# Ratio attention with one head's keys in four pieces, a two-body loop on TensorE, and values two turns behind the numerators

## The chip, the cores and the metric

The kernel runs on one core of one Trainium2 chip. The metric is device time in microseconds (us): 4883.2 us, the median of three runs (4881.33, 4883.20 and 4885.29). A core has five engines that run side by side and meet only at semaphores: TensorE (PE, with its weight loads shown as PEld), VectorE (DVE), ScalarE (ACT), GpSimd (POOL) and SyncE (SP, which issues the DMAs here).

## What is computed

The first of the reference's two parts is a "ratio attention" over 4096 tokens, 16 heads of 16 channels. The second part, two layers of windowed attention and a gated MLP, is not touched by the change and stands here only as a name.

```python
q = jax.nn.elu(q) + 1
k = jax.nn.elu(k) + 1
rot_q, rot_k = apply_rope(q), apply_rope(k)
attn_num = jnp.einsum('bhid,bhjd->bhij', rot_q, rot_k)
attn_denom = jnp.einsum('bhid,bhjd->bhij', q, k)
attn_weights = attn_num / attn_denom          # no softmax: a plain quotient
out = jnp.einsum('bhij,bhjd->bhid', attn_weights, v)
out = out.transpose(0, 2, 1, 3).reshape(B, N, D) @ w_out + b_out
# then: modulation, windowed attention and gated MLP, twice
```

For each head the quotient is a 4096 x 4096 matrix, and it is formed element by element.

## The kernel before

`project_qkv` makes q, k (plain and rotated, each split into three bf16 parts that add up to the fp32 value) and v. The parts go to HBM. `ratio_attention` follows, then `close_attention`, two times `window_attention` and `gated_mlp`.

**How the ratio attention is tiled.** A **body** is one head and one chunk of 512 queries: 16 heads x 8 chunks = 128 bodies. In a body the 4096 keys are 32 **tiles** of 128, paired into 16 **units**, and grouped into eight **quads** of four tiles. The work of a body is:

- PE, denominators (`den`, into `ps_d`): one unit each, eight small matmuls of 32 columns on four column groups. PSUM holds two units (`u % 2`).
- ACT (`rsqrt`): 1/sqrt|x| of a unit from `ps_d` into the ring `y` of eight units.
- ACT or POOL (`square`): the unit of `y` squared, which makes the reciprocal. ACT squares the units in `ACT_SQ`, POOL the other eleven.
- PE, numerators (`numerator`, into `ps_n`): one tile each, four small matmuls; three PSUM slots (`NRING`), so a numerator waits for the product three tiles earlier.
- DVE: numerator times reciprocal, one tile each, into the ring `wt` of `WRING` tiles.
- PE, values (`values`): a quad of `wt` tiles against `v_pair`, in fp32, summed into `ps_o` over the body. `v_pair` holds the values of two heads.
- DVE (`copy_out`): the finished `ps_o` of the last body, copied to `osb` ahead of tile `COPY_AT`; SP stores it. The first values of a body, which overwrite `ps_o`, wait for that copy (`out_copied`).

**What sets the order.** Each engine's instructions stand in the order in which they are written. On PE the function `body` writes, for each quad, N D N N D N V: N is a numerator, D a denominator unit that is `AHEAD` = 3 units ahead of the quad, V the values of the quad before this one. The denominators at the end of a body belong to the next body. A denominator waits for the `rsqrt` two units earlier. PE's loops are: over eight pairs of heads (`h2`), in it the two heads written out (`par`), in each a loop of three turns over two bodies and then two more bodies written out. So the code of one turn of the outer loop is eight bodies long.

**Loads.** All of a head's keys lie in `kf` and `kr` (plain, rotated), twice, so that the next head's are loaded while this one's are used; `load_k` issues 12 DMAs of 16 rows at the head's first numerator, and PE waits for all of them (`k_loaded`). A chunk of queries is loaded with 12 DMAs of 16 rows by `load_q`. Once in 16 bodies POOL copies the values of the next two heads to `v_pair`, just before its square of unit `STAGE_AT`; the values of the new pair wait for it (`v_staged`).

Of the kernel before, what the change touches and what calls it, by code (L numbers as in the profile page):

```python
# [9 lines left out]
BF16 = mybir.dt.bfloat16  # L10
ds = bass.ds

P = 128
N, D = 4096, 256
DH = D // P
# [39 lines left out]
PROJECT = ("c_loaded ident_loaded x_loaded0 x_loaded1 wmod_loaded wmod_rest_loaded bout_loaded mean_loaded eps_loaded w_loaded b_loaded swap_loaded tab_loaded0 tab_loaded1 "  # L55
# [39 lines left out]
def project_qkv(nc, a, c, s, later, xT, v_all, parts):  # L95


    with ExitStack() as t:
# [47 lines left out]
        @block.sync  # L146
        def _(sp):
            def load_x(i):
                if there(i):
                    if i >= 2:  # L150
                        sp.wait_ge(s["x_turned"], i - 1)
                    sp.dma_start(xn[:, i % 2], x_rows[i]).then_inc(s[f"x_loaded{i % 2}"], 16)

            def load_tables(i):
                if there(i):
                    if i >= 2:
                        sp.wait_ge(s["sin_done"], (i - 1) * QK)
                        sp.wait_ge(s["cos_done"], (i - 1) * 2)
                    sp.dma_start(cos[:, i % 2], a["k_cos"][:, i * CH:(i + 1) * CH]).then_inc(s[f"tab_loaded{i % 2}"], 16)
                    sp.dma_start(sin[:, i % 2], a["k_sin"][:, i * CH:(i + 1) * CH]).then_inc(s[f"tab_loaded{i % 2}"], 16)  # L160

            def store(i, n, kind):
                sp.wait_ge(s[f"part{n + 1}_{NAME[kind]}"], 2 * i + 2)
                sp.dma_start(parts[n][kind * QK:(kind + 1) * QK, :, i * CH:(i + 1) * CH].rearrange("m p n -> p m n"),
                             (p1, p2, p3)[n][:, kind]).then_inc(s[f"stored{n + 1}_{NAME[kind]}"], 16)
# [6 lines left out]
            sp.dma_start(c.eps[:], a["k_eps"]).then_inc(s["eps_loaded"], 16)  # L172
# [3 lines left out]
            sp.dma_start(swap[:], a["k_swap"]).then_inc(s["swap_loaded"], 16)  # L176
# [69 lines left out]
        def _(pe):  # L246
# [83 lines left out]
            pe.wait_ge(s["mean_loaded"], 16)  # L330
# [5 lines left out]
            pe.wait_ge(s["w_loaded"], 16)  # L336
# [12 lines left out]
            pe.wait_ge(s["swap_loaded"], 16)  # L349
# [4 lines left out]
        def _(act):  # L354
# [81 lines left out]
            act.wait_ge(s["eps_loaded"], 16)  # L436
# [140 lines left out]
def ratio_attention(nc, a, v_all, parts, groups_out):  # L577
# [3 lines left out]
    with ExitStack() as t:  # L581
# [7 lines left out]
        kf = sb("kf", [KROWS, 2, N], BF16)  # L589
        qr = sb("qr", [KROWS, 2, CH], BF16)  # L590
        kr = sb("kr", [KROWS, 2, N], BF16)
# [7 lines left out]
        k_loaded = sem("k_loaded")  # L599
# [9 lines left out]
        LOADS = 16 * 2 * len(QPART)  # L609
        COLS = P // GROUPS  # L610

        RS0, W0, AV0, STORED0 = 2, 2 * YRING, WRING - GROUPS, 16 * GROUPS + ONE
# [15 lines left out]
        def _(sp):  # L628
            def load(dst, order, qk, row, col, n, done):
                for f in range(2):  # L630
                    for g, part in enumerate(order):
                        rows = parts[part][2 * (2 * f + qk):2 * (2 * f + qk) + 2].rearrange("m p n -> (m p) n")
                        sp.dma_start(dst[f][g * E:(g + 1) * E, :], rows[ds(row, E), ds(col, n)]).then_inc(done, 16)

            def load_k(h, par):
                load((kf[:, par], kr[:, par]), KPART, 1, sp.snap(h * E), 0, N, k_loaded)

            def load_q(h, col, slot):
                load((qf[:, slot], qr[:, slot]), QPART, 0, h, col, CH, q_loaded[slot])
# [11 lines left out]

            def head(h, par, more):
                row = sp.snap(h * E)
                if more:
                    sp.wait_ge(num_done, h * (NC * TILES) + 1)
                    sp.wait_ge(k_loaded, h * LOADS + LOADS)
                    load_k(h + 1, 1 - par)
# [5 lines left out]
                for slot in range(2):  # L663
                    n = sp.snap(h * NC + (NC - 2 + slot))
                    if more:
                        next_q(n, slot, sp.snap(h * E + E), slot * CH)
                    elif slot == 0:

                        sp.wait_ge(num_done, n * TILES + TILES)
                        sp.wait_ge(q_loaded[0], BODIES // 2 * LOADS)  # L670
                        sp.sem_inc(q_loaded[0], LOADS)
                        sp.wait_ge(k_loaded, H * LOADS)
                        sp.sem_inc(k_loaded, LOADS)
                    store(n, row, par, (NC - 2 + slot) * CH)

            load_q(0, 0, 0)
            load_k(0, 0)
# [33 lines left out]
        def _(pe):  # L711
# [6 lines left out]
            def den(par, slot, u):  # L718
                for j in (0, 1):
                    mm = by_columns(ps_d[:, u % 2, j, :], kf[:, par], (2 * u + j) * P, qf[:, slot])  # L720
                mm.then_inc(den_done, 1)

            def numerator(nt, par, slot, tile):
                pe.wait_ge(w_ready, nt + (bank_before(tile) + 1 + W0))
                by_columns(ps_n[:, tile % NRING, :], kr[:, par], tile * P, qr[:, slot]).then_inc(num_done, 1)
# [7 lines left out]
            def body(h, i2, par, slot, last):  # L733

                n = pe.snap(h * NC + i2 * 2 + slot)
                nt = pe.snap(n * TILES)
                nu = pe.snap(n * UNITS)
                par_nx, slot_nx = (1 - par if last else par), 1 - slot

                def ahead(u):  # L740
                    if u == UNITS:
                        pe.wait_ge(q_loaded[slot_nx], ((n + 1) // 2) * LOADS + LOADS)
                        if last:
                            pe.wait_ge(k_loaded, (h + 1) * LOADS + LOADS)
                    pe.wait_ge(rsqrt_done, nu + (u - 1 + RS0))
                    if u < UNITS:
                        den(par, slot, u)
                    else:
                        den(par_nx, slot_nx, u - UNITS)
# [18 lines left out]
            pe.wait_ge(k_loaded, LOADS)  # L768
# [3 lines left out]
            for u in range(AHEAD):  # L772
                if u >= 2:
                    pe.wait_ge(rsqrt_done, u - 1 + RS0)
                den(0, 0, u)
            with pe.Fori(0, H // 2) as h2:
                for par in range(2):
                    h = pe.snap(h2 * 2 + par)
                    with pe.Fori(0, NC // 2 - 1) as i2:
                        for slot in range(2):  # L780
                            body(h, i2, par, slot, False)
                    for slot in range(2):
# [938 lines left out]
def build(nc, a, out):  # L1721
    parts = [nc.dram_tensor(f"qk_part{n}", [4 * DH, P, N], BF16, kind="Internal").ap() for n in range(NPART)]
# [78 lines left out]
```

## Time and profile before

| what | us |
|---|---|
| median of three runs | 4883.2 |
| the profiled execution's own time | 4879.12 |
| its span, first to last instruction | 4877.3 |
| span's part before the ratio attention's first matmul | 263.6 |
| ratio attention, first matmul to last output copy | 2779.4 |

Engines over the whole span: PE 94% busy, DVE 78%, ACT 71%, POOL 65%. These shares average over stages with different limits; only the ratio attention is touched by the change in more than a line, and it takes 57% of the span. A busy PE means little by itself, since the ends of matmuls are modelled: the start times of its groups in the timeline tell its pace better. In the timeline view equal instructions that follow each other are merged into one row, with the count at its end; a row's second column is then the time from the first one's start to the last one's end.

### The profile page before, as it was taken

The page shows a single profiled execution, that of the slowest core. Times are in us where ns is not written, and L with a number is a line of the kernel's source. Part 1 is how long each engine was busy: PE and PEld are TensorE (multiplying, and loading weights), DVE is VectorE, ACT ScalarE, POOL GpSimd, SP SyncE. Part 2 cuts the span into 40 slices and gives each one's busy share as a digit, 9 for nine tenths or more (in the row PEclk, how much of TensorE's full clock was granted, in tenths as well). Part 3 has the DMA queues.
Part 4 walks back from the last instruction along what each step waited for, and adds up shares of the span by engine and source line. Part 5 has one row for each costly group of instructions (what it writes and reads, how often), then busy time and mean ns, then how long its engine had stood idle before and what let it go on. Part 6 is the DMA issues. An engine that isn't in the chain of part 4 may idle for free. (4 is left out here: it accounts for less than half of the span.)

```text
span 4877.3 us, 146762 instructions
## 1 busy us (share of the span) xinstructions
PE 4565.6 (94%) x49548; PEld 2192.2 (45%) x49548; DVE 3791.8 (78%) x5638; ACT 3444.5 (71%) x4607; POOL 3152.6 (65%) x2078
## 2 busy tenths in 40 slices
PE   7689999999999999999999999589998998999899
PEld 4333333333333333333333333257775436667543
DVE  6879999999999999999999999566664326776433
ACT  5579989899899899899899898145554224555422
POOL 5789999999999999999999999122221002222110
PEclk9889999999999999999999999799999999999999
DMA  4421011011101101110110100400000000000000
GB/s 139 160 41 29 16 30 28 18 28 29 31 15 29 31 15 29 30 28 17 29 30 17 28 18 14 157 26 4 4 4 18 0 0 27 4 4 4 1 13 22
DMA packets 147335, 142.19 MB, mean 29 GB/s; under 512 B 62937, under 2 KB 123521, under 8 KB 144001
## 3 DMA queue, kind: packets, MB, share of 16 engines
q1 hardware_dynamic: 147072, 138.35, 12.1%
q8 instruction: 207, 3.39, 0.3%
q14 instruction: 56, 0.45, 0.0%
HBM read 92.05 MB, written 46.14 MB: 28 GB/s over the span
## 5 line engine op out<-in xcount | busy, mean ns | idle before, releaser
L696 POOL TENSOR_TENSOR y<-y 128x1024 f32<-128x1024 f32 x1408 | 2632.6, 1895 | 146.3 <-ACT y L796 146.2
L832 DVE TENSOR_TENSOR wt<-ps_n,y 128x512 f32<-128x512 f32 x4096 | 2538.0, 684 | 203.2 <-PE ps_n L714 83.9
L796 ACT ACTIVATE y<-ps_d 128x1024 f32<-128x1024 f32 x2048 | 1998.7, 1024 | 254.4 <-PE ps_d L714 237.4
L714 PE MATMUL ps_n<-qr,kr 96*32 96x512 bf16 x16384 | 1435.4, 381 | 24.1 <-issue 23.9
L714 PE MATMUL ps_d<-qf,kf 96*32 96x512 bf16 x16408 | 1250.3, 380 | 6.7 <-ACT y L796 0.4
L730 PE MATMUL ps_o<-wt,v_pair 128*32 128x512 f32 x8200 | 1071.2, 596 | 6.5 <-DVE osb L820 0.8
L714 PEld LDWEIGHTS ps_n<-qr,kr 96*32 96x32 bf16 x16384 | 431.1, 94 | 871.5 <-DVE wt L832 607.3
L714 PEld LDWEIGHTS ps_d<-qf,kf 96*32 96x32 bf16 x16408 | 427.1, 96 | 621.5 <-issue 276.2
L804 ACT ACTIVATE y<-y 128x1024 f32<-128x1024 f32 x640 | 673.9, 1053 | 0.0
L1318 ACT ACTIVATE wa_pr<-wa_sm,wa_mn 128x256 f32<-128x256 f32 x512 | 255.2, 500 | 324.4 <-DVE wa_mn L1401 324.4
L1145 POOL TENSOR_TENSOR wa_u<-wa_u,wa_vs 128x256 f32<-128x256 f32 x64 | 46.8, 731 | 660.1 <-DVE wa_vs L1369 660.1
L1188 PE MATMUL wa_ps_p<-w_qkv_l,wa_hst 128*128 128x512 f32 x768 | 370.1, 619 | 15.0 <-POOL wa_hst L1131 15.0
L730 PEld LDWEIGHTS ps_o<-wt,v_pair 128*32 128x32 f32 x8200 | 241.1, 111 | 202.2 <-DVE osb L820 63.0
L1690 DVE SCALAR_TENSOR_TENSOR mlp_hm<-mlp_ps_a,b,mlp_ge 128x512 f32<-128x512 f32 x96 | 72.0, 750 | 322.7 <-PE mlp_ps_a L1573 314.7
L1651 ACT ACTIVATE mlp_ge<-mlp_ps_g,b 128x512 f32<-128x512 f32 x96 | 66.0, 688 | 337.9 <-PE mlp_ps_g L1573 337.9
L1526 POOL TENSOR_TENSOR mlp_sqsum<-mlp_sq 128x512 f32<-128x512 f32 x16 | 20.3, 1268 | 372.9 <-ACT mlp_sq L1628 372.9
L1229 PEld LDWEIGHTS wa_ps_ov<-wa_vv,wa_pT 128*128 128x128 f32 x2048 | 243.3, 192 | 30.8 <-issue 30.8
L1229 PE MATMUL wa_ps_ov<-wa_vv,wa_pT 128*128 (+1 forms) x2048 | 242.8, 272 | 1.1 <-issue 1.1
L1188 PEld LDWEIGHTS wa_ps_p<-w_qkv_l,wa_hst 128*128 128x128 f32 x768 | 138.1, 193 | 185.6 <-issue 185.6
L1573 PE MATMUL mlp_ps_g<-mlp_hn,w 128*128 128x512 f32 (+1 forms) x384 | 186.2, 608 | 7.5 <-DVE mlp_hn L1681 7.5
L1325 ACT ACTIVATE wa_pT<-wa_ps_t 128x1024 f32<-128x1024 f32 x128 | 131.2, 1025 | 86.4 <-PE wa_ps_t L1215 86.4
L1396 DVE TENSOR_TENSOR wa_sm<-wa_ps_sc,wa_masks 128x1024 f32<-128x1024 f32 x128 | 156.2, 1220 | 44.3 <-PE wa_ps_sc L1206 44.3
(155 smaller groups left out, 4075.9 us busy)
## 6 DMA issues: line engine op xcount, KB each, us to landing
qk_part<-p SPq DMA_DIRECT2D x48, 512.0 KB, 3.4
value_groups<-osb SPq DMA_DIRECT2D x512, 32.0 KB, 1.6
og<-value_groups SPq DMA_DIRECT2D x32, 512.0 KB, 7.6
qf<-qk_part SPq DMA_DIRECT2D x768, 16.0 KB, 1.6
qr<-qk_part SPq DMA_DIRECT2D x768, 16.0 KB, 1.6
kf<-qk_part SPq DMA_DIRECT2D x96, 128.0 KB, 4.6
kr<-qk_part SPq DMA_DIRECT2D x96, 128.0 KB, 7.4
xn<-in_L_attn_x SPq DMA_DIRECT2D x8, 512.0 KB, 4.8
```

What stands on the lines that cost most here:

```text
L696: nc.gpsimd.tensor_tensor(y[:, r], y[:, r], y[:, r], ALU.mult).then_inc(sq_pool, 1)
L714: mm = nc.tensor.matmul(out[COLS * g:COLS * (g + 1)], stationary[:, at + COLS * g:at + COLS * (g + 1)], moving, start=True, stop=True)
L730: nc.tensor.matmul(ps_o[32 * g:32 * g + 32, :], v_pair[:, tile, :], wt[:, tile % WRING, :], start=(quad == 0), stop=(quad == QUADS - 1)).t ...
L796: nc.scalar.activation(y[:, u % YRING], ps_d[:, u % 2], ACT.Abs_reciprocal_sqrt).then_inc(rsqrt_done, 1)
L804: nc.scalar.activation(y[:, q % YRING], y[:, q % YRING], ACT.Square).then_inc(sq_act, 1)
L832: nc.vector.tensor_tensor(wt[:, tile % WRING, :], ps_n[:, tile % NRING, :], y[:, u % YRING, tile % 2, :], ALU.mult).then_inc(w_ready, 1)
L1188: mm = nc.tensor.matmul(ps_p[:, n, :], hst[:, par, k, :], w[:, k, n * INNER:(n + 1) * INNER], start=(k == 0), stop=(k == DH - 1))
L1229: mm = nc.tensor.matmul(ps_o[:, h // 2, (h % 2) * FD:(h % 2 + 1) * FD], pT[:, g, r * 2 + xx, slot, :], vv[:, ds(at[slot] + h * FD, FD)], s ...
L1318: nc.scalar.activation(pr[:, g, hh, :], sm[:, g, hh, :], ACT.Exp, bias=mn[:, g, hh:hh + 1], scale=-1.0, accum_out=den[:, par, h:h + 1]).th ...
L1325: nc.scalar.activation(pT[:, g].rearrange("p h s n -> p (h s n)"), ps_t[:].rearrange("p a n -> p (a n)"), ACT.Copy)\
L1396: nc.vector.tensor_tensor(sm[:, g].rearrange("p (r x) n -> p r x n", r=2), ps_s[:].rearrange("p r (x n) -> p r x n", x=2), bcast(bcast(mas ...
L1573: return nc.tensor.matmul((ps_g if n else ps_a)[at:at + size, x % 2, :], w1[:, k, n * HID + lo:n * HID + lo + size], hn[:, par, k, :], sta ...
```

## The change

- Queue and order on PE: a quad is now N N D N D N V, `AHEAD` is 4, and V is the values of the quad two back (`VLAG` = 2). `wt` has 16 slots in place of 8.
- PE's loops: one loop of 64 turns over two bodies, in place of the outer loop over pairs of heads with its inner loops. Its turn is 690 instructions of the built program, an inner loop's turn before was 680.
- `kf` and `kr` hold one head, in four pieces of 1024 keys, each with a semaphore of its own. A piece of the next head is loaded when the numerators of the head's last body have passed it, and the denominators wait at the first unit of each piece.
- A load of queries or of a piece of keys is 6 DMAs, of 48, 32 and 16 rows for the plain and for the rotated part, in place of 12 of 16 rows. The three HBM tensors of parts become one.
- `copy_out` stands ahead of tile 8 in place of 5, the staging of `v_pair` ahead of POOL's unit 7 in place of 5, and ACT squares units 2, 4, 8, 12 and 14 in place of 1, 4, 7, 10 and 13.
- In `project_qkv` the loads of `eps` and `swap` signal semaphores that others already use: PE's first mean waits for `eps` too, and its first use of `w_qkv` for `swap` too.

PE, one quad inside a body. `ps_n` is a numerator, `ps_d` a denominator unit, `ps_o` the values; REGISTER_ALU computes the count for a wait. Before:

```order
L714 MATMUL ps_n<-qr,kr 32x512 x4
L745 REGISTER_ALU
L714 MATMUL ps_d<-qf,kf 32x512 x8
L724 REGISTER_ALU
L714 MATMUL ps_n<-qr,kr 32x512 x4
L724 REGISTER_ALU
L714 MATMUL ps_n<-qr,kr 32x512 x4
L745 REGISTER_ALU
L714 MATMUL ps_d<-qf,kf 32x512 x8
L724 REGISTER_ALU
L714 MATMUL ps_n<-qr,kr 32x512 x4
L730 MATMUL ps_o<-wt,v_pair 32x512 x4
```

And the same quad in the changed kernel:

```order
L730 MATMUL ps_n<-qr,kr 32x512 x4
L742 REGISTER_ALU
L730 MATMUL ps_n<-qr,kr 32x512 x4
L758 REGISTER_ALU
L730 MATMUL ps_d<-qf,kf 32x512 x8
L742 REGISTER_ALU
L730 MATMUL ps_n<-qr,kr 32x512 x4
L758 REGISTER_ALU
L730 MATMUL ps_d<-qf,kf 32x512 x8
L742 REGISTER_ALU
L730 MATMUL ps_n<-qr,kr 32x512 x4
L748 MATMUL ps_o<-wt,v_pair 32x512 x4
```

The first denominator unit moved behind the second numerator; the number of matmuls in a quad is the same.

DVE, around the output copy, with the semaphores that each row waits for. Before, ahead of the second tile of quad 1 (tile 5):

```order
L832 TENSOR_TENSOR wt<-ps_n,y 128x512 [waits av_done,sq_pool]
L818 REGISTER_ALU
L819 ISA [waits av_done]
L820 COPY osb<-ps_o 128x512 [waits out_stored]
L827 REGISTER_ALU
L832 TENSOR_TENSOR wt<-ps_n,y 128x512 [waits av_done,num_done]
```

And in the changed kernel, ahead of the first tile of quad 2 (tile 8):

```order
L842 TENSOR_TENSOR wt<-ps_n,y 128x512 [waits av_done,num_done]
L828 REGISTER_ALU
L829 ISA [waits av_done]
L830 COPY osb<-ps_o 128x512 [waits out_stored]
L837 REGISTER_ALU
L628 REGISTER_ALU [waits num_done]
L842 TENSOR_TENSOR wt<-ps_n,y 128x512 [waits av_done,sq_act]
```

The copy moved three tiles later, and PE's values that wait for it moved a whole quad later.

SP, the load of the next head's keys. Before it stands at the head's start, 12 DMAs of 16 rows of all 4096 keys:

```order
L656 ISA [waits num_done]
L633 ISA [waits k_loaded]
L633 DMA kf<-qk_part 16x4096 x6
L633 ISA
L633 DMA kr<-qk_part 16x4096 x6
L658 UNCONDITIONAL_BRANCH
```

In the changed kernel it stands at the head's end, behind the store of the last but one body; this is the first of four pieces:

```order
L655 DMA value_groups<-osb 16x512
L664 ISA
L641 ISA [waits num_done]
L641 DMA kf<-qk_parts 48x1x1024
L641 ISA
L641 DMA kf<-qk_parts 32x1x1024
L641 ISA
L641 DMA kf<-qk_parts 16x1024
L641 ISA
L641 DMA kr<-qk_parts 48x1x1024
```

The load moved from 8 bodies ahead of its use to about one body ahead of it.

The diff, cut to its core:

```diff
-WRING = 8
+WRING = 16
+VLAG = 2
 NRING = 3
-AHEAD = 3
+AHEAD = 4
+PIECES = 4
-COPY_AT = 5
-STAGE_AT = 5
-ACT_SQ = (1, 4, 7, 10, 13)
+COPY_AT = 8
+STAGE_AT = 7
+ACT_SQ = (2, 4, 8, 12, 14)
...
-            pe.wait_ge(s["mean_loaded"], 16)
+            pe.wait_ge(s["mean_loaded"], 32)
-            pe.wait_ge(s["w_loaded"], 16)
+            pe.wait_ge(s["w_loaded"], 32)
...
             def load(dst, order, qk, row, col, n, done):
                 for f in range(2):
-                    for g, part in enumerate(order):
-                        rows = parts[part][2 * (2 * f + qk):2 * (2 * f + qk) + 2].rearrange("m p n -> (m p) n")
-                        sp.dma_start(dst[f][g * E:(g + 1) * E, :], rows[ds(row, E), ds(col, n)]).then_inc(done, 16)
+                    rows = parts[:, 2 * (2 * f + qk):2 * (2 * f + qk) + 2].rearrange("t m p n -> t (m p) n")
+                    at = 0
+                    for k, group in enumerate((3, 2, 1)):
+                        if order is QPART:
+                            src = rows[0:group, ds(row, E), ds(col, n)]
+                        else:
+                            src = rows[k:k + 1, ds(row, E), ds(col, n)].broadcast_to([group, E, n])
+                        sp.dma_start(dst[f][at:at + group * E, :], src).then_inc(done, 16)
+                        at += group * E
...
+            def next_k(h, row, p):
+                used = sp.snap(h * (NC * TILES) + ((NC - 1) * TILES + (p + 1) * (TILES // PIECES)))
+                sp.wait_ge(num_done, used)
+                load_k(row, p)
...
-            def den(par, slot, u):
+            def den(slot, u, k_ready):
+                if u % KUNITS == 0:
+                    pe.wait_ge(k_loaded[u // KUNITS], k_ready)
...
                 for quad in range(QUADS):
                     tile, u = GROUPS * quad, 2 * quad + AHEAD
-                    numerator(nt, par, slot, tile)
+                    numerator(nt, slot, tile)
+                    numerator(nt, slot, tile + 1)
                     ahead(u)
-                    numerator(nt, par, slot, tile + 1)
-                    numerator(nt, par, slot, tile + 2)
+                    numerator(nt, slot, tile + 2)
                     ahead(u + 1)
-                    numerator(nt, par, slot, tile + 3)
-
-                    pe.wait_ge(w_ready, nt + (tile + W0))
-                    if quad == 1:
+                    numerator(nt, slot, tile + 3)
+
+                    pe.wait_ge(w_ready, nt + (tile - GROUPS + W0))
+                    if quad == VLAG:
                         pe.wait_ge(v_staged, n // PAIR + 1)
                         pe.wait_ge(out_copied, n + 1)
-                    values((quad - 1) % QUADS)
+                    values((quad - VLAG) % QUADS)
...
-            with pe.Fori(0, H // 2) as h2:
-                for par in range(2):
-                    h = pe.snap(h2 * 2 + par)
-                    with pe.Fori(0, NC // 2 - 1) as i2:
-                        for slot in range(2):
-                            body(h, i2, par, slot, False)
-                    for slot in range(2):
-                        body(h, NC // 2 - 1, par, slot, slot == 1)
+            with pe.Fori(0, BODIES // 2) as i:
+                for slot in range(2):
+                    body(i, slot)
             pe.wait_ge(w_ready, BODIES * TILES + W0)
+            values(QUADS - 2)
             values(QUADS - 1)
```

## Rows read from the trace of the kernel before

**Rows 1.** Windows, ratio attention: length, busy us by engine (count), PE clock, DMA share, GB/s

```profile
263.60:3043.00 2779.40, 2741.67 (x41000) 1082.81 (x41000) 2604.01 (x4225) 2538.09 (x2688) 2640.84 (x1416) 0.99 0.13 25
```

**Rows 2.** Timeline, DVE: start us, us, engine line op out<-in xcount [idle before <-releaser]

```profile
274.23 0.68 DVE L820 COPY osb<-ps_o 128x512 f32<-128x512 f32 x1
...
1202.09 0.68 DVE L820 COPY osb<-ps_o 128x512 f32<-128x512 f32 x1
...
1223.43 0.68 DVE L820 COPY osb<-ps_o 128x512 f32<-128x512 f32 x1
1224.03 1.28 DVE L832 TENSOR_TENSOR wt<-ps_n,y 128x512 f32<-128x512 f32 x2
...
3023.51 0.68 DVE L820 COPY osb<-ps_o 128x512 f32<-128x512 f32 x1
```

**Rows 3.** Timeline, PE, inside the body that starts near 1199 us

```profile
1202.39 0.39 PE L714 MATMUL ps_n<-qr,kr 96*32 96x512 bf16 x4
1202.82 1.06 PE L730 MATMUL ps_o<-wt,v_pair 128*32 128x512 f32 x8
...
1206.35 0.39 PE L714 MATMUL ps_n<-qr,kr 96*32 96x512 bf16 x4
...
1207.00 0.60 PE L714 MATMUL ps_n<-qr,kr 96*32 96x512 bf16 x8
...
1208.08 1.03 PE L730 MATMUL ps_o<-wt,v_pair 128*32 128x512 f32 x8
1208.94 0.39 PE L714 MATMUL ps_n<-qr,kr 96*32 96x512 bf16 x4
1209.16 0.60 PE L714 MATMUL ps_d<-qf,kf 96*32 96x512 bf16 x8
...
1212.18 0.60 PE L714 MATMUL ps_n<-qr,kr 96*32 96x512 bf16 x8
1212.83 0.61 PE L714 MATMUL ps_d<-qf,kf 96*32 96x512 bf16 x8
```

**Rows 4.** Timeline, ACT and POOL, same body

```profile
1203.70 2.90 ACT L796 ACTIVATE y<-ps_d 128x1024 f32<-128x1024 f32 x3
1206.50 1.05 ACT L804 ACTIVATE y<-y 128x1024 f32<-128x1024 f32 x1
...
1209.89 1.03 ACT L796 ACTIVATE y<-ps_d 128x1024 f32<-128x1024 f32 x1 [0.51 <-PE ps_d L714]
...
1211.00 13.06 POOL L696 TENSOR_TENSOR y<-y 128x1024 f32<-128x1024 f32 x7 [0.56 <-ACT y L796]
```

**Rows 5.** Waits, ratio attention: engine line <- waited for: us, times, longest us

```profile
PE ps_n L714 <- issue: 23.9, 7, 4.0
```

**Rows 6.** Timeline, PE and POOL, where a new pair of heads begins

```profile
611.20 1.03 PE L730 MATMUL ps_o<-wt,v_pair 128*32 128x512 f32 x8
615.35 0.40 PE L714 MATMUL ps_n<-qr,kr 96*32 96x512 bf16 x4 [3.11 <-issue]
...
619.32 1.04 POOL L703 COPY v_pair<-v_all 128x1024 f32 x1
```

**Rows 7.** Timeline, the ratio attention's start: SP's issues, POOL's clearing, PE's first matmul

```profile
244.13 2.67 SPq L633 DMA_DIRECT2D qf<-qk_part  x6
...
244.13 3.51 POOL L689 MEMSET wt<- 128x4096 f32 x1 [3.45 <-POOLq L98]
...
263.60 1.94 PE L771 MATMUL ps_o<-wt,v_pair 128*32 128x512 f32 x8 [32.95 <-DMA kr<-qk_part]
```

**Rows 8.** Timeline, SP: a store and the key load behind it

```profile
446.67 1.88 SPq L645 DMA_DIRECT2D value_groups<-osb  x4
449.23 2.99 SPq L633 DMA_DIRECT2D kf<-qk_part  x6
```

**Rows 9.** Windows over a key load, and over the next stage's loads `og<-value_groups`

```profile
450.70:462.60 11.90, 11.85 (x184) 4.59 (x172) 11.25 (x20) 10.94 (x12) 11.34 (x7) 1.00 0.99 134
...
3052.00:3058.00 6.00, 0.00 (x0) 0.00 (x0) 0.95 (x1) 0.00 (x0) 0.91 (x1) 0.50 1.00 358
```

More of the change, by code:

```diff
@@ L171, in _ @@
             sp.dma_start(c.mean_w[:], a["k_mean"]).then_inc(s["mean_loaded"], 16)
-            sp.dma_start(c.eps[:], a["k_eps"]).then_inc(s["eps_loaded"], 16)
+            sp.dma_start(c.eps[:], a["k_eps"]).then_inc(s["mean_loaded"], 16)
             sp.dma_start(w[:], a["L0_attn_w_qkv"].rearrange("(h p) n -> p h n", p=P)).then_inc(s["w_loaded"], 16)
@@ L175, in _ @@
             sp.dma_start(bv[:], a["L0_attn_b_qkv"][2 * D:3 * D].partition_broadcast(P)).then_inc(s["b_loaded"], 16)
-            sp.dma_start(swap[:], a["k_swap"]).then_inc(s["swap_loaded"], 16)
+            sp.dma_start(swap[:], a["k_swap"]).then_inc(s["w_loaded"], 16)
             load_tables(0)
@@ L348, in _ @@
             pe.wait_ge(s["bias_kept"], 2)
-            pe.wait_ge(s["swap_loaded"], 16)
             for i in range(0, NC + 1):
@@ L435, in _ @@
             square(0)
-            act.wait_ge(s["eps_loaded"], 16)
+            act.wait_ge(s["mean_loaded"], 32)
             logarithm(0)
@@ L598, in ratio_attention @@
         ps_o = t.enter_context(nc.psum_tensor("ps_o", [P, CH], F32))
-        k_loaded = sem("k_loaded")
+        k_loaded = [sem(f"k_loaded{p}") for p in range(PIECES)]
         q_loaded = [sem("q_loaded0"), sem("q_loaded1")]
@@ L630, in load, with load_k, load_q @@
                 for f in range(2):
-                    for g, part in enumerate(order):
-                        rows = parts[part][2 * (2 * f + qk):2 * (2 * f + qk) + 2].rearrange("m p n -> (m p) n")
-                        sp.dma_start(dst[f][g * E:(g + 1) * E, :], rows[ds(row, E), ds(col, n)]).then_inc(done, 16)
[L635 to L639, printed above, removed]
+                    rows = parts[:, 2 * (2 * f + qk):2 * (2 * f + qk) + 2].rearrange("t m p n -> t (m p) n")
[7 more added lines that the diff above has]
+                        at += group * E
+            def load_k(row, p):
+                at = p * KCOLS
+                load((kf[:, at:at + KCOLS], kr[:, at:at + KCOLS]), KPART, 1, row, at, KCOLS, k_loaded[p])
+            def load_q(row, col, slot):
+                load((qf[:, slot], qr[:, slot]), QPART, 0, row, col, CH, q_loaded[slot])
             def store(n, row, par, col):
@@ L662, in head @@
                         store(n, row, par, sp.snap(i * (2 * CH) + slot * CH))
-                for slot in range(2):
[L664 to L674, printed above, removed]
+                six, seven = sp.snap(h * NC + (NC - 2)), sp.snap(h * NC + (NC - 1))
+                if more:
+                    nxt = sp.snap(h * E + E)
+                    next_q(six, 0, nxt, 0)
+                    store(six, row, par, (NC - 2) * CH)
+                    for p in range(PIECES):
+                        next_k(h, nxt, p)
+                    next_q(seven, 1, nxt, CH)
+                else:
+                    sp.wait_ge(q_loaded[0], BODIES // 2 * LOADS)
+                    sp.sem_inc(q_loaded[0], LOADS)
+                    sp.wait_ge(k_loaded[0], H * LOADS)
+                    sp.sem_inc(k_loaded[0], LOADS)
+                    store(six, row, par, (NC - 2) * CH)
+                store(seven, row, par, (NC - 1) * CH)
             load_q(0, 0, 0)
-            load_k(0, 0)
+            for p in range(PIECES):
+                load_k(0, p)
             load_q(0, CH, 1)
@@ L731, in values, with body @@
                                      start=(quad == 0), stop=(quad == QUADS - 1)).then_inc(av_done, 1)
-            def body(h, i2, par, slot, last):
-                n = pe.snap(h * NC + i2 * 2 + slot)
+            def body(i, slot):
+                n = pe.snap(i * 2 + slot)
                 nt = pe.snap(n * TILES)
                 nu = pe.snap(n * UNITS)
-                par_nx, slot_nx = (1 - par if last else par), 1 - slot
+                k_ready = pe.snap((n // NC) * LOADS + LOADS)
                 def ahead(u):
[L741 to L744, printed above, removed]
@@ L745, in ahead @@
                     pe.wait_ge(rsqrt_done, nu + (u - 1 + RS0))
                     if u < UNITS:
-                        den(par, slot, u)
+                        den(slot, u, k_ready)
                     else:
-                        den(par_nx, slot_nx, u - UNITS)
+                        if u == UNITS:
+                            pe.wait_ge(q_loaded[1 - slot], (i + slot) * LOADS + LOADS)
+                        den(1 - slot, u - UNITS, ((n + 1) // NC) * LOADS + LOADS)
                 for quad in range(QUADS):
@@ L774, in _ @@
                     pe.wait_ge(rsqrt_done, u - 1 + RS0)
-                den(0, 0, u)
-            with pe.Fori(0, H // 2) as h2:
-                for par in range(2):
-                    h = pe.snap(h2 * 2 + par)
-                    with pe.Fori(0, NC // 2 - 1) as i2:
-                        for slot in range(2):
-                            body(h, i2, par, slot, False)
-                    for slot in range(2):
-                        body(h, NC // 2 - 1, par, slot, slot == 1)
+                den(0, u, LOADS)
+            with pe.Fori(0, BODIES // 2) as i:
+                for slot in range(2):
+                    body(i, slot)
             pe.wait_ge(w_ready, BODIES * TILES + W0)
+            values(QUADS - 2)
             values(QUADS - 1)
@@ L1721, in build @@
 def build(nc, a, out):
-    parts = [nc.dram_tensor(f"qk_part{n}", [4 * DH, P, N], BF16, kind="Internal").ap() for n in range(NPART)]
+    parts = nc.dram_tensor("qk_parts", [NPART, 4 * DH, P, N], BF16, kind="Internal").ap()
     groups = nc.dram_tensor("value_groups", [GROUPS, D, N], F32, kind="Internal").ap()
```

25 lines of the change are left out of this document (11 added, 14 removed).

## The prediction

> **What bounds the kernel now.** Only the ratio attention is changed in more than a line, so the first view is the one by stretch: 2779.4 of the 4877.3 us, PE's clock at full speed (0.99), and DVE, ACT and POOL all busy for 91 to 95% of it [rows 1]. Four engines that full mean that shares don't name the bound; the pace has to be read from start times. DVE's output copy comes once in a body, so two copies in a row give the body: 1202.09 and 1223.43, that is 21.34 us. From the first copy to the last but one there are 127 bodies and 2749.28 us; 127 x 21.34 = 2710.2, so 39.1 us lie elsewhere, at seven places [rows 2, 5].
>
> Next, what PE needs in a body. Where it runs without a gap a quad takes 2.59 us (numerators at 1206.35 and 1208.94): N 0.22, D 0.43, V 0.86 [rows 3]. Eight quads are 20.72, so PE loses 0.62 us a body. Two places carry most of it. V of quad 1 could start at 1202.39 + 0.22 = 1202.61 and starts at 1202.82, since the output copy ends at 1202.77 [rows 2, 3]: 0.21. And a D starts at 1212.83 where the two numerators from 1212.18 end their turn at 1212.61 [rows 3]: 0.22, waiting for the reciprocal root of the unit that holds its PSUM bank. The rest is in steps under 0.1.
>
> The seven other places are the starts of a pair of heads. V ends its turn at 611.20 + 0.86 = 612.06, the next N starts at 615.35: 3.3 us in which PE waits for nothing but its own instructions ("issue"; seven times) [rows 5, 6]. They come where the outer loop jumps back over eight bodies of code. The inner loop jumps back over two bodies, twice in a head, and the body stays 21.34 there. At the same places POOL's copy of the values delays PE by about its own 1.04 us [rows 6].
>
> So PE's order of work bounds the stage, at 97% of its own pace, with all others close behind.
>
> **Sum, part by part.** It is made against the profiled execution's 4879.1 us; the median shown is 4.1 us above, which is added at the end.
>
> *The body's order: -50 us.* I lay out one quad of the new order from the old durations, time 0 at its N0. PE: N0 0, N1 0.22, D 0.43, N2 0.86, D' 1.08, N3 1.51, V 1.72, next quad 2.59.
> - DVE starts a product 0.60 after its N at the earliest and makes one each 0.60 [rows 2]; the old order gives the same 0.60 from N to product where DVE waits. Products start at 0.60, 1.20, 1.80, 2.40, and DVE is free at 3.00, 0.19 before the next quad's first product. N3 needs N0's product out of its slot: 0.60 + 0.68 and a small wake-up is 1.34, before 1.51. No loss.
> - The copy now stands before quad 2. The last V of the old body starts at 1.72 in quad 1 and is over about 2.9, when DVE is nearly free (3.00), so the copy hardly waits. It takes 0.60 [rows 2]; product N0 of quad 2 starts 0.41 late, and N3 of that quad, needing its slot, goes at 1.74 in place of 1.51: **0.23 us lost**. The first V that waits for the copy stands at 1.72 + 0.23 of quad 2, 0.6 us after the copy's end, so the old 0.21 is gone.
> - ACT: a unit's D at 0.43 reaches ACT 0.73 later (1209.16 to 1209.89 [rows 3, 4]), at 1.16; a root takes 0.94 and a square 0.95 [rows 4]. D' of the next quad needs the root that starts about 2.1 to be over (3.15); it stands at 3.67. Quads with a square run over by 0.2 us, two in a row by 0.4; still in time. The old 0.22 is gone.
> - POOL: 11 squares at (13.06 - 1.90) / 6 = 1.86 are 20.5 us [rows 4], under any body of 20.72 or more. It starts 1.11 after the root's start (1209.89 to 1211.00 [rows 4]). With units 0, 1, 3, 5, 6, 7, 9, 10, 11, 13, 15, the worst queue is before unit 11, which waits 1.5 us and is ready 0.3 us before its product. AHEAD = 4 gives D about 0.9 to 1.5 us more lead than before, and that is what makes room here. No loss.
>
> New body 20.72 + 0.23 = 20.95, 0.39 less; 128 times, 50 us. Bounds: 20.72 (-79 us) and 21.34 (nothing).
>
> *The outer loop: -31 us.* PE's new loop jumps back 63 times over two bodies, 690 instructions where the inner loop has 680, and that jump shows no cost now. The stall of 3.3 us and more at seven places goes. The staging of values stays: POOL reaches unit 7 about 7.1 us into the body, copies for 1.04, and the first V of the pair, due at 7.1, starts about 1.1 late. 39.1 - 7 x 1.1 = 31.
>
> *The start: -9.5 us.* SP starts at 244.13, and PE at 263.60, when all 24 loads of queries and keys are in [rows 7]. Now PE needs 6 DMAs of queries (2.7 us of issue), and 6 of the first piece: issued by 249.6, landed between 252 (the piece is a quarter of what a key load moves, at 134 GB/s 2.9 us [rows 9]) and 255. POOL's clearing of `wt` doubles to 7.0 us and ends at 251 [rows 7], `v_pair` about 1 us later, so it hides. I take 254. *The end: +1.5 us*, for one more V (0.86) with nothing behind it and a denominator unit that nobody uses (0.43).
>
> *Keys in one buffer: +19 us.* Here lies a new wait, and what queues behind it on PE is everything. In the head's last body (time 0 at its start) SP stores the last but one body after the copy, at about 6.4; four issues of 0.47 and the gap behind them [rows 8] put the first piece's issue at 8.6, and data flows 1.5 us later (449.23 to 450.7 [rows 8, 9]), at 10.1. PE needs the pieces at D of quad 6 of this body, 16.2, and then every two quads: 21.4, 26.5, 31.9. The last tile of each piece is used before that, at about 5, 10, 15 and 20 us. How long a piece takes, no row shows, as no transfer here takes rows in three groups. Low bound: all 16 queues share each, at the 134 GB/s of the old key load: 2.9 us a piece, always in time, 0. High bound: the built transfer's source is 3 (or 2) groups of 16 rows, and one queue takes one group. Then the busiest queue carries 2 x (32 + 32 + 2) KB = 135 kB of each piece; a queue moves 358 / 16 = 22.4 GB/s of rows of this size [rows 9], so 6.0 us. The four are in at 16.4, 22.4, 28.4 and 34.4, and PE is 2.5 us late at the end: 15 x 2.5 = 38 us. I take the middle, 19.
>
> The Trainium skill (DMA: Bandwidth & Descriptors, section "Why a DMA increments its semaphore by 16 and not by 1") says that a transfer runs on the largest number of engines up to 16 that divides the slowest dimension of both its sides; by it the transfer of 48 rows gets three and that of 32 two. That is the high bound; the sum would be 19 us higher, 4832. The trace agrees so far as it can: transfers of 16 rows fill all 16 queues (share 0.99 [rows 9]).
>
> *Free edits.* The waits for `eps` and `swap` come long after both landed; nothing is queued behind them. The 12 DMA issues fewer per body free only SP, which is idle.
>
> Sum: 4879.1 - 50 - 31 - 9.5 + 1.5 + 19 = 4809; with the 4.1 us of the median, **4813 us**.
>
> **Rivals.**
> 1. *POOL becomes the bound.* Its 20.5 us are 98% of the new body; if it wakes late once or twice a body, as it now does (0.56 at 1211.00 [rows 4]), the body is 21.1 to 21.3. For it: 0.3 us of margin at unit 11. Against it: the longer lead. At 21.2, +32 us: 4845. Chance 0.22.
> 2. *No new waits at all.* Pieces in time, and the copy's 0.23 lost in slack: 4813 - 19 - 29 = 4765. For it: the low bounds above. With pieces in time alone, 4794. Chance 0.15 for 4760 to 4785.
> 3. *One queue for each group of 16 rows*, the high bound as it stands: 2.5 us at each of 15 heads, 4813 + 19 = 4832. For it: the built transfer's shape. Chance 0.20 for 4825 to 4840.
> 4. *Slower: keys come late.* PE stops once a head until the pieces drain through two or three queues. It decides above -89 = 15 x 5.9 us a head: four pieces done by 31.9 + 5.9, 6.9 us each, so below 19.6 GB/s a queue. For it: in the old key load each of the 16 queues gives only 134 / 16 = 8.4 GB/s [rows 9], into 16 rows. At 15 GB/s (9.0 us a piece) the fourth is in at 46.1, 14.2 us a head, 213 us: 5007. Against it: the 22.4 of a queue that writes elsewhere, and three queues that write to different rows. Chance 0.10.
> 5. *The loop doesn't stay.* If ten more instructions make the jump back as dear as the outer one, 63 x 3.3 = 208 us: 5002. Chance 0.02.
>
> **How the numbers follow.** The forecast (4785 to 4825: pieces between their bounds, body near 20.95) has 0.31, rival 1 0.22, rival 2 0.15, rival 3 0.20, rival 4 0.10, rival 5 0.02. A range for 8 in 10 leaves out rivals 4 and 5, the far end of rival 1 and that of rival 2: 4768 to 4858. Measurement can tell about 0.2% (10 us) from no change. The forecast and rivals 1 to 3 are faster by more; the part of rival 4 near its deciding point is within it: faster 0.86, same 0.03, slower 0.11.
>
> **What would show it.** The body between two output copies: 20.95 (rival 1: 21.2, and POOL without a gap; rival 2: 20.72). V of quad 2 not waiting for the copy, and one N3 in that quad 0.2 late. No "issue" wait of 3 us at pairs of heads. PE's first matmul near 254. At 15 head changes the copies' distance shows the pieces' lateness: 0 to 2.5 us more than a body. I am wrong if the body stays at 21.3, or if the heads' change costs over 5 us.

## The result and the profile after

The changed kernel takes **4854.7 us** (median of five runs, 4851.8 to 4859.2) against 4881.7 us for the kernel before, measured anew with it (median of five, 4873.3 to 4885.3). The ratio is 0.9947, 95% interval 0.9932 to 0.9961: faster by 27 us, where 70 were forecast. The time lies inside the range, close to its upper end. The profiled execution took 4855.0 us, span 4853.1, so the two profiles differ by 24.1 us.

The last output copy comes 22.3 us earlier (3020.44, before 3042.72), so nearly all of the gain is in the ratio attention. DVE's output copies again give the body; this is DVE's timeline of the changed kernel (columns as in [rows 2]):

```profile
268.63 0.69 DVE L830 COPY osb<-ps_o 128x512 f32<-128x512 f32 x1
...
1192.99 0.69 DVE L830 COPY osb<-ps_o 128x512 f32<-128x512 f32 x1
...
1214.34 0.69 DVE L830 COPY osb<-ps_o 128x512 f32<-128x512 f32 x1
1214.95 2.47 DVE L842 TENSOR_TENSOR wt<-ps_n,y 128x512 f32<-128x512 f32 x4
...
1235.68 0.69 DVE L830 COPY osb<-ps_o 128x512 f32<-128x512 f32 x1
...
3020.44 0.69 DVE L830 COPY osb<-ps_o 128x512 f32<-128x512 f32 x1 [2.12 <-PE ps_o L748]
```

1192.99 to 1214.34 is 21.35 us, and the next is 21.34: **the body didn't change at all**. The last copy but one is at 3002.43, so 127 bodies take 2733.80 us, and 2733.80 - 127 x 21.35 = 22.4 us lie outside the body's pace; before it was 39.1. That makes -15.5 us between the first and the last copy but one (+1.3 of the body, -16.7 of what lies outside it). The first copy is 5.6 us earlier though it stands three tiles later in the body, and the last body's distance is 1.2 us shorter; together the four parts make the 22.3 us.

That the pace stayed doesn't mean that the work stayed. PE's timeline shows, in order, the start, three waits at one change of heads, the quad of an output copy, and a body's first quad:

```profile
251.66 1.93 PE L785 MATMUL ps_o<-wt,v_pair 128*32 128x512 f32 x8 [21.43 <-POOL v_pair L706]
256.09 1.90 PE L730 MATMUL ps_d<-qf,kf 96*32 96x512 bf16 x16 [2.50 <-DMA kr<-qk_parts]
...
430.11 0.62 PE L730 MATMUL ps_d<-qf,kf 96*32 96x512 bf16 x8 [0.53 <-DMA kr<-qk_parts]
441.29 0.61 PE L730 MATMUL ps_d<-qf,kf 96*32 96x512 bf16 x8 [0.25 <-DMA kr<-qk_parts]
446.93 0.61 PE L730 MATMUL ps_d<-qf,kf 96*32 96x512 bf16 x8 [0.28 <-DMA kr<-qk_parts]
...
1213.92 0.61 PE L730 MATMUL ps_n<-qr,kr 96*32 96x512 bf16 x8
1214.35 0.61 PE L730 MATMUL ps_d<-qf,kf 96*32 96x512 bf16 x8
1214.78 0.39 PE L730 MATMUL ps_n<-qr,kr 96*32 96x512 bf16 x4
1214.99 0.61 PE L730 MATMUL ps_d<-qf,kf 96*32 96x512 bf16 x8
1215.68 0.40 PE L730 MATMUL ps_n<-qr,kr 96*32 96x512 bf16 x4
...
1228.87 1.04 PE L748 MATMUL ps_o<-wt,v_pair 128*32 128x512 f32 x8
1229.73 0.95 PE L730 MATMUL ps_n<-qr,kr 96*32 96x512 bf16 x8
1230.51 0.61 PE L730 MATMUL ps_d<-qf,kf 96*32 96x512 bf16 x8
```

Where nothing waits, two numerators (x8) take 0.43 us of PE's turn: 1213.92 to 1214.35. Two places are longer.
- The quad of the copy: D' starts at 1214.99 and ends its turn at 1215.42, and N3 starts at 1215.68, **0.26 us** late. Its slot waits for the product that stands behind the copy.
- A body's first quad: the two numerators of 1229.73 hold the row until 1230.51, 0.78 in place of 0.43, **0.35 us** late, since the second can't start before its weights are loaded at 1230.28.

The weight loads of these two numerators (PEld) show what they waited for, DVE's product that frees the slot:

```profile
1215.68 0.10 PEld L730 LDWEIGHTS ps_n<-qr,kr 96*32 96x32 bf16 x4 [0.57 <-DVE wt L842]
...
1230.28 0.10 PEld L730 LDWEIGHTS ps_n<-qr,kr 96*32 96x32 bf16 x4 [0.49 <-DVE wt L842]
```

The old gaps of 0.21 and 0.22 [rows 3] aren't there any more. 20.72 + 0.26 + 0.35 = 21.33: the new body is as long as the old one by coincidence, with two new waits in place of two old ones and of the small steps beside them. The gap at a body's start has its cause in the ring of PSUM slots. `NRING` is 3, a body has 32 tiles, and 32 is no multiple of 3; each body starts again with slot 0. Inside a body a numerator finds its slot after three tiles, but tile 1 of a body takes the slot of tile 31, only two tiles back. (Tile 0 takes the slot of tile 30, two back as well, but the 0.86 us of values stand ahead of it.) In the old order a denominator (0.43) stood ahead of tile 1; N N asks for the slot that much sooner, and DVE hasn't made the product yet. Experiments 1 and 3 test this.

What PE waits for between 263 and 2900 us (waited for: us in total, times, longest):

```profile
PE ps_d L730 <- DMA kr<-qk_parts: 9.7, 23, 1.4
PE ps_n L730 <- DVE wt L842: 7.9, 51, 0.2
PE ps_o L748 <- POOL v_pair L719: 4.3, 8, 0.6
```

The "issue" wait of [rows 5] is gone. What stays is the wait for keys at the ends of heads (23 times) and, at pairs, the one for the staging of values. A reader who goes by this view alone misses the body's two waits: the profile counts only 7.9 us against `wt`, though 0.26 + 0.35 in 128 bodies are 78. Waits of a numerator are mostly put down to its weight load, and the idle time of weight loads (718.5 us against `wt` in the same stretch) is mostly hidden behind other work. The start times show the loss.

### The profile page after: what moved, and what is told of

Same layout as the page of the kernel before. It is cut to its first block and busy times, and to the rows that moved or that the text cites. A ratio compares the mean times of both kernels' runs of the same rounds, so it can differ in the third digit from the quotient of the medians.

```text
span 4853.1 us, 146728 instructions
## 1 busy us (share of the span) xinstructions
PE 4539.9 (94%) x49564; PEld 2276.8 (47%) x49564; DVE 3796.4 (78%) x5638; ACT 3450.3 (71%) x4607; POOL 3144.5 (65%) x2078
## 5 line engine op out<-in xcount | busy, mean ns | idle before, releaser
L730 PE MATMUL ps_n<-qr,kr 96*32 96x512 bf16 x16384 | 1473.2, 380 | 28.3 <-DVE wt L842 8.3
L730 PEld LDWEIGHTS ps_n<-qr,kr 96*32 96x32 bf16 x16384 | 456.0, 95 | 1010.8 <-DVE wt L842 750.8
L730 PEld LDWEIGHTS ps_d<-qf,kf 96*32 96x32 bf16 x16416 | 456.6, 96 | 423.0 <-ACT y L806 36.2
L748 PEld LDWEIGHTS ps_o<-wt,v_pair 128*32 128x32 f32 x8208 | 257.6, 111 | 163.5 <-issue 9.1
```

The costliest lines, as they stand in the source:

```text
L730: mm = nc.tensor.matmul(out[COLS * g:COLS * (g + 1)], stationary[:, at + COLS * g:at + COLS * (g + 1)], moving, start=True, stop=True)
L748: nc.tensor.matmul(ps_o[32 * g:32 * g + 32, :], v_pair[:, tile, :], wt[:, tile % WRING, :], start=(quad == 0), stop=(quad == QUADS - 1)).t ...
```

## Experiments

The first four kernels ask where the body's forecast 0.39 us went and what the loop's jump costs. Theory F (the first quad; the expectations call it R, for the ring): 0.35 is lost at tile 1, 0.26 at the copy, and both can be had back separately. Theory P, a rival (the prediction's first): POOL's 20.5 us of squares hold the body at 21.3, and moving waits on PE gains nothing.

**1. Only the first quad in the old order** (all of the change otherwise kept):

```diff
                     numerator(nt, slot, tile)
+                    if quad == 0:
+                        ahead(u)
                     numerator(nt, slot, tile + 1)
-                    ahead(u)
+                    if quad > 0:
+                        ahead(u)
```

> The changed kernel with quad 0 alone in the old order (N D N N D N V). Theory R (the ring of three PSUM slots starts anew in each body, 32 is no multiple of 3, so tile 1 needs the slot of tile 31, two tiles back, and the second of two numerators in a row waits there about 0.33 us): the second numerator no longer waits, body 21.35 - 0.33 = 21.02 us between output copies, 128 x 0.33 = 42 us less, about 4813 us. Theory P (POOL's eleven squares, or some loop of engines, hold the body at 21.3 whatever PE's order is): body 21.3, time 4855 as the changed kernel.

Measured: 4816.0 us (4810.9 to 4820.5), ratio 0.9873 [0.9856, 0.9889]; body 21.00. PE's timeline, a body's first quad and the copy's:

```profile
1213.82 0.40 PE L730 MATMUL ps_n<-qr,kr 96*32 96x512 bf16 x4
1214.04 0.62 PE L730 MATMUL ps_d<-qf,kf 96*32 96x512 bf16 x8
1214.47 0.62 PE L730 MATMUL ps_n<-qr,kr 96*32 96x512 bf16 x8
...
1220.08 0.62 PE L730 MATMUL ps_d<-qf,kf 96*32 96x512 bf16 x8
1220.77 0.40 PE L730 MATMUL ps_n<-qr,kr 96*32 96x512 bf16 x4
```

N, D, N follow at 0.22 and 0.43 without a gap, and the copy's quad keeps its 0.26 (1220.77 - 1220.08 - 0.43). One row of code moved in one quad of eight gives 39 us more than the change as it was: 0.35 x 128 = 45, less 3.6 by which the heads' ends grew (25.9 us outside the body's pace in place of 22.4), and the rest is within the spread of the runs. F holds; P falls, since POOL's work is the same.

**2. The output copy on ACT** in place of DVE, ahead of the root of unit 8:

```diff
+            def copy_out(n):
+                act.wait_ge(av_done, n * TILES + WRING)
+                act.wait_ge(out_stored, n * (16 * GROUPS) + ONE)
+                nc.scalar.activation(osb[:], ps_o[:], ACT.Copy).then_inc(out_copied, 1)
             with act.Fori(0, BODIES) as n:
                 for u in range(UNITS):
+                    if u == COPY_UNIT:
+                        copy_out(n)
                     rsqrt(n, u)
...
-                    if tile == COPY_AT:
-                        copy_out(n)
```

> The changed kernel with the output copy on ACT, ahead of the root of unit 8, in place of DVE. Theory R with its second term (DVE's copy makes the fourth numerator of quad 2 wait about 0.26 us): that wait goes, body 21.35 - 0.26 = 21.09, 33 us less, about 4822 us. Theory P: ACT becomes busier by 0.6 us a body and POOL stays as it is, so body 21.3 or more, 4855 or more.

Measured: 4825.5 us (4825.1 to 4826.8), ratio 0.9889 [0.9872, 0.9905]; body 21.07, that is 0.28 less. So the copy's wait on DVE is worth about what the row said, 0.26, and ACT takes the copy in at no visible cost to the body; what stays, 21.07 - 20.72 = 0.35, is the first quad.

**3. The old order N D N N D N V in all quads** (`AHEAD` 4, 16 slots, two-body loop and the rest as changed):

```diff
                     numerator(nt, slot, tile)
-                    numerator(nt, slot, tile + 1)
                     ahead(u)
+                    numerator(nt, slot, tile + 1)
                     numerator(nt, slot, tile + 2)
```

> The changed kernel with the old order N D N N D N V in all eight quads, everything else as changed. Theory R, if the order matters at a body's start alone: body 21.02 as with quad 0 alone, about 4813 us. If the new order is worth something in the other quads (the second denominator's wait of 0.22 us comes back): 21.1 to 21.25, 4823 to 4842. Theory P: 21.3.

Measured: 4816.2 us (4814.3 to 4819.5), ratio 0.9872 [0.9856, 0.9889]; body 21.00. The same as experiment 1: seven quads of N N D are worth nothing that can be measured, and the eighth costs 39 us. The old wait of 0.22 for ACT doesn't come back with the old order, so it went with the longer lead (`AHEAD` 4) or the other choice of ACT's squares; these two weren't told apart.

**4. PE's loop written out over eight bodies**, with 15 jumps back in place of 63:

```diff
-            with pe.Fori(0, BODIES // 2) as i:
-                for slot in range(2):
-                    body(i, slot)
+            with pe.Fori(0, BODIES // 8) as i8:
+                for part in range(4):
+                    for slot in range(2):
+                        body(pe.snap(i8 * 4 + part), slot)
```

> The changed kernel with PE's loop written out over eight bodies, 16 turns, so 15 jumps over as much code as the old outer loop had. If the old stall at pairs of heads was the jump: 15 times 3.3 to 4.6 us, 50 to 69 us more, 4905 to 4924, with issue waits of 3 to 5 us on PE. If the stall came from the keys or the staged values: no change, 4855.

Measured: 4936.3 us (4934.2 to 4937.0), ratio 1.0115 [1.0098, 1.0132], 82 us more than the changed kernel, or 5.4 us a jump, where 3.3 to 4.6 were expected: the direction is right, the size is not. The body stays at 21.36; the extra sits at 15 places of 26.6 to 28.6 us. Waits of PE and of its weight loads, 250 to 3100 us:

```profile
PE ps_n L730 <- issue: 49.6, 19, 3.3
...
PEld ps_n L730 <- issue: 129.6, 214, 4.2
```

The stops themselves last 2.5 to 3.3 us, much as before the change (23.9 us in seven [rows 5]). The rest comes behind them. Windows of 6 us from PE's restart on (us, then busy time of PE, PEld, DVE, ACT and POOL with counts, PE's granted clock, DMA share, GB/s):

```profile
439.70:445.70 6.00, 5.99 (x46) 2.52 (x50) 2.67 (x4) 2.99 (x3) 1.58 (x1) 0.50 0.26 76
617.40:623.40 6.00, 5.96 (x50) 2.46 (x54) 2.67 (x4) 2.99 (x3) 1.55 (x1) 0.50 0.24 75
795.80:801.80 6.00, 4.84 (x76) 3.05 (x80) 3.84 (x7) 3.58 (x4) 1.90 (x1) 1.00 0.26 79
```

Of the 14 stops over 2.5 us, ten are followed by a granted clock of 0.50 to 0.54 (1.2 GHz of 2.4) and four by 1.00: 46 to 50 matmuls in 6 us against 66 to 76. Seven of the 14 stand between the two heads of a pair, where no values are staged: the four that keep the clock are bodies of 26.6 to 26.9 us, the other three take 27.9 to 28.2. Each holds a wait for keys too, of 0.2 to 0.9 us; without it the four are 4.7 us above 21.35 on average and the three 6.2. So a stop costs some 4.7 us where the clock stays, among them a second "issue" wait of 1.1 to 1.7 us a few instructions on, and some 1.5 us more where the clock falls. Windows of the kernel before show the same: granted clock 0.50 to 0.72 behind five of the seven stops. The prediction's 39.1 us held this cost without naming it.

The other three experiments take the theory further: where do the heads' ends cost, do the parts add, and what are values two turns behind worth?

**5. The first piece of the next head's keys issued ahead of the store**, one step earlier on SP:

```diff
                     next_q(six, 0, nxt, 0)
+                    next_k(h, nxt, 0)
                     store(six, row, par, (NC - 2) * CH)
-                    for p in range(PIECES):
+                    for p in range(1, PIECES):
                         next_k(h, nxt, p)
```

> The changed kernel with SP's load of the first key piece ahead of the store of the last but one body, so about 3.5 us earlier. Theory Q (the pieces come late, since the busiest of few queues needs about 5.5 us for each and the first is issued behind that store): PE's waits for keys at 15 head changes go, the two bodies around a head change lose most of their 1 us, 10 to 16 us less, about 4842 us. If the head changes' excess has another source (the store, the queries, the staged values): no change, 4855.

Measured: 4843.8 us (4842.4 to 4847.0), ratio 0.9929 [0.9914, 0.9944], 11 us less than the changed kernel. SP's timeline of the changed kernel shows what stood in the way, a store and then two issues of 2.15 us for each piece:

```profile
419.62 1.86 SPq L655 DMA_DIRECT2D value_groups<-osb  x4
421.76 2.16 SPq L641 DMA_DIRECT2D kf<-qk_parts  x3
424.11 2.17 SPq L641 DMA_DIRECT2D kr<-qk_parts  x3
```

Waits of PE in experiment 5, 250 to 3100 us:

```profile
PE ps_n L731 <- DVE wt L843: 16.3, 107, 0.2
PE ps_o L749 <- POOL v_pair L720: 5.4, 8, 0.7
PE ps_d L731 <- DMA kr<-qk_parts: 3.0, 2, 2.4
```

The keys' 23 waits in the loop are down to one (the longer of the two stands ahead of the loop). The copies' distances show only the seven starts of a pair now, 22.2 us each: 0.87 us for the staging of values, some 6 us in all.

**6. Experiments 1, 2 and 5 together** (their edits, nothing else).

> The three changes together: quad 0 in the old order, output copy on ACT, first key piece ahead of the store. If the losses add as theory R has it: body 21.35 - 0.35 - 0.28 = 20.72, PE's own pace of eight quads of 2.59, and heads without the late keys: 4855 - 39 - 29 - 12 = 4775 us. If POOL's eleven squares become the bound on the way (theory P in its weak form): body 20.8 to 21.0, 4785 to 4810.

Measured: **4765.2 us** (4763.6 to 4769.3), ratio 0.9770 [0.9757, 0.9784], faster than both kernels. PE's timeline, a body's first quad and the rows behind it:

```profile
1218.41 1.07 PE L749 MATMUL ps_o<-wt,v_pair 128*32 128x512 f32 x8
1219.27 0.42 PE L731 MATMUL ps_n<-qr,kr 96*32 96x512 bf16 x4
1219.49 0.64 PE L731 MATMUL ps_d<-qf,kf 96*32 96x512 bf16 x8
1219.92 0.64 PE L731 MATMUL ps_n<-qr,kr 96*32 96x512 bf16 x8
1220.35 0.64 PE L731 MATMUL ps_d<-qf,kf 96*32 96x512 bf16 x8
1220.78 0.42 PE L731 MATMUL ps_n<-qr,kr 96*32 96x512 bf16 x4
1220.99 1.07 PE L749 MATMUL ps_o<-wt,v_pair 128*32 128x512 f32 x8
```

The quads are 2.59 us each, the body 20.71, which is PE's own 8 x 2.59 = 20.72. The parts of the body add: 0.35 + 0.28 = 0.63 = 21.35 - 20.72. The whole gains more than its parts, 89.5 us where the three alone gave 39 + 29 + 11 = 79: in experiments 1 and 2 the faster body made the heads' ends longer (by 3.6 and some 4 to 5 us outside the body's pace), and with the keys in time it doesn't. POOL is still not the bound at this pace; its row among the waits, 250 to 2950 us, says that it still waits for ACT, less than before the edits (133.0 us in 260 waits in the changed kernel):

```profile
POOL y L713 <- ACT y L810: 51.0, 138, 7.5
```

PE's only wait of note in the loop is the staging at a pair of heads, 8.7 us in eight places; a body there takes 22.05. Whether an earlier staging hides it at this pace was not tried.

**7. Values one turn behind** (`VLAG` 1, with the copy at tile 5 and the staging at unit 5 as before, 16 slots kept):

```diff
-VLAG = 2
+VLAG = 1
...
-COPY_AT = 8
-STAGE_AT = 7
+COPY_AT = 5
+STAGE_AT = 5
...
-                    pe.wait_ge(w_ready, nt + (tile - GROUPS + W0))
+                    pe.wait_ge(w_ready, nt + (tile - (VLAG - 1) * GROUPS + W0))
...
-            values(QUADS - 2)
             values(QUADS - 1)
```

> The changed kernel with the values one turn behind the numerators again, the output copy ahead of tile 5 and the staging ahead of POOL's unit 5 as before. Theory R's hand schedule: the values of quad 1 wait for the copy again, 0.21 us a body, and the copy makes a numerator of the next quad wait 0.1 to 0.15 in place of 0.26: body 21.4 to 21.5, 4860 to 4874 us. If the two turns were what made room for the rest: the old sum, body 21.34 + 0.33 = 21.67, about 4896.

Measured: 4841.6 us (4839.1 to 4846.8), ratio 0.9929 [0.9914, 0.9944]; body 21.43. The body came as expected, the time did not: it is 13 us less than the changed kernel in place of more. Weight loads of PE, 250 to 3100 us, of the ones that wait for the copy:

```profile
PEld ps_o L748 <- DVE osb L829: 63.4, 128, 0.5
```

The values do wait for the copy once in a body again, and the body is 0.08 us longer (10 us in all). But the copies' distances show nothing any more at pairs or heads (sum -0.1 us): in PE's waits one of 0.4 us for keys is left in the loop, and none for the staged values. The copy three tiles earlier lets SP store and load keys earlier, and the staging two units earlier is done in time. Three numbers changed together here, so which of the two earlier steps is worth what stays open; together they give some 22 us back. So values two turns behind, with the later copy and staging that the change gave them, were no gain by themselves.

## Why the prediction missed

**The step that failed** is "The body's order: -50 us": the body took 21.35 us in place of 20.95, so the term was worth nothing. The prediction had named a body that stays at 21.3 as the sign of being wrong. The hand schedule laid out one quad inside a body and gave every numerator a slot three tiles back. At a body's seam, tile 1, it is two tiles back, and the order N N, the very thing laid out, needs it first there. The schedule's own times show the loss: the product of N3 starts at 2.40 and takes 0.68, so it is over at 3.08, while the second numerator of the next body stands at 2.59 + 0.22 = 2.81. That is 0.27 and a wake-up; 0.35 was measured. 0.35 us x 128 = 45 us; forecast with it, the body would have been 20.95 + 0.35 = 21.30, and the sum 4858, where 4854.7 was measured. The working's "N3 needs N0's product out of its slot" holds for N3 of every quad; the same question wasn't asked of the second numerator of a body.

**What held.** The copy's new wait was 0.26 (0.23 forecast), and both old waits went. The outer loop: 39.1 us fell to 7.0 in experiment 5, where the keys are all but in time, so -32 (-31 forecast), with a staging of 0.87 (1.1). The start: the first denominator at 256.09, against 265.28 before, is -9.2 (-9.5). First copy and last distance together give -6.8, against -9.5 + 1.5 = -8.

**What held by luck.** At the start two errors cancel. The first piece of keys was in at 256.09, not at 254, since three issues on SP took 1.9 to 2.1 us where 1.4 were laid out. But PE's first matmuls, which no longer wait for keys, ran at 251.66 and were out of the way.

**Slips in the working.** A body has six DMA issues fewer, not 12, since a load of queries went from 12 to six. And SP isn't idle where it counts: three issues of the new shape take 2.15 us there, and the order of SP's work at a head's end was worth 11 us (experiment 5). The high bound's four times come to 16.1, 22.1, 28.1 and 34.1 from its own 10.1 and 6.0 us a piece, so PE would be 2.2 us late, not 2.5.

**Late keys** cost 11 us by experiment 5's median (15.4 by what lies outside the body's pace in the two traces, 22.4 and 7.0), where 19 were taken from the middle of 0 and 38. The mechanism is that of the high bound, one queue to a group of 16 rows. The page's packets show it. Before:

```profile
DMA packets 147335, 142.19 MB, mean 29 GB/s; under 512 B 62937, under 2 KB 123521, under 8 KB 144001
q8 instruction: 207, 3.39, 0.3%
```

After:

```profile
DMA packets 136781, 139.09 MB, mean 29 GB/s; under 512 B 43352, under 2 KB 103936, under 8 KB 136704
q8 instruction: 23, 0.38, 0.0%
```

The packets under 512 B, among them those that signal the end of a transfer on each queue that it used, fell by 19585. Before, 1728 loads of queries and keys on 16 queues make 27648; now 384 threes on 3 + 2 + 16 queues make 8064; the difference is 19584. That is what the Trainium skill says (DMA: Bandwidth & Descriptors, section "Why a DMA increments its semaphore by 16 and not by 1"), and the trace agrees: 48 rows in three groups use three queues, 32 use two. The size was off. A piece's packets of 2 KB took 84 ns in the median, 24 GB/s a queue in place of 22.4. By that, a piece of 135 kB on the busiest queue takes 5.5 us in place of 6.0, and with the prediction's other times the four are in at 15.6, 21.1, 26.6 and 32.1, almost level with PE's 16.2, 21.4, 26.5 and 31.9. Measured are 0.53 + 0.25 + 0.28 = 1.1 us at the change of heads from 430.11 to 446.93, and 9.7 us in all 23 waits. So this estimate is somewhat low; the mean of the 2 KB packets was 148 ns from 424 to 442 us, and what slowed some of them was not tested.

One head change cost more than its wait. Behind PE's longest wait for keys the granted clock fell, here PE's row and the window behind it (columns as in experiment 4):

```profile
1984.70 0.61 PE L730 MATMUL ps_d<-qf,kf 96*32 96x512 bf16 x8 [1.38 <-DMA kr<-qk_parts]
...
1985.00:1988.00 3.00, 3.00 (x32) 0.92 (x28) 1.38 (x2) 2.55 (x3) 0.78 (x2) 0.61 0.35 85
```

This body took 24.78 us, 3.4 more than the others, of which 1.4 are the wait.

**The rivals.** Rival 1 (POOL) named a body of 21.1 to 21.3, and the measured 21.35 would have passed for it; POOL's waits for ACT and experiments 1 and 6 refute it. Rival 2 gave 4765 for no waits in the body and keys in time; experiment 6 reaches that state by other edits, and takes 4765.2 (runs from 4763.6 to 4769.3, so the last digits agree by chance). Rival 3 had the right queues at over twice the price. Rivals 4 and 5 didn't come: PE waits 1.4 us at most for a piece, and the two-body loop jumps back 63 times with no "issue" wait of PE's matmuls and none over 1.0 us of its weight loads.

## What to carry to other kernels

A hand schedule of the steady state isn't finished until it is laid over the loop's seam: where a ring's length doesn't divide the tiles of a turn, a slot comes back early, and an order that is free everywhere else can cost there all that it was to gain. An unchanged pace says nothing on whether the expected waits went; compare start times place by place, since two new waits can stand in for two old ones. When a copy is moved back to relieve one engine, follow what starts behind it on the queue that stores and loads: in experiment 5 that order alone was worth 11 us.

## What was not expected of the hardware

- A stop of PE of 2.5 to 3.3 us at a jump costs more than itself, some 4.7 us where the clock stays and 6.2 where it falls (experiment 4). Behind it, instructions come slowly (the second "issue" waits), and in ten of 14 cases the granted clock was 0.50 to 0.54 in the 6 us that followed. The instruction queue shows what is fetched: 207 packets with 3.39 MB before, 23 with 0.38 MB after, 399 with 6.54 MB in experiment 4. The Trainium skill (Runtime: NRT & Kernel Launch, section "Instruction fetch mechanics") says that code is refilled in blocks of 16 KiB and that a branch out of what is held waits for the fetch; 3.39 MB in 207 packets are 16.4 kB each, and the jump over two bodies shows no stop where the one over eight does, so the trace agrees.
- ACT copied 128x512 out of PSUM once a body at no cost to the pace (experiments 2 and 6), though it was 91% busy before [rows 1]. The copy takes 0.6 us of ACT, and PE's matmuls waited 1.8 us in all for roots in experiment 2. The longer lead of the denominators may be why; that was not tested.
